# A chain of four attention and feed-forward layers: first attention with rows normalised between the sums, and another order in its prologue

## The diff under test

In the loop, DVE's `sums(b+1)` takes the number of the batch to be normalised and calls `apply(b+2)` between its first and second reduction; the call behind the sums goes away.

In the prologue:

- The three DMAs of x's first two batches, ident and ones share the semaphore x_first; spare_slot is issued behind the mask and ident_b, and const_loaded counts ident_b, spare_slot and gates. DVE, ACT and PE wait for x_first = 3 x 16.
- The key bias bk0 is laid out as two columns for each pair of heads (zeros in the other head's half), so one matmul over 128 rows takes the place of two over 64, and all biases land in bank 4; DVE copies them with one instruction.
- PE makes keys 0 and 1 right behind the transposes, then the first half of wvo0, keys 2 to 5, scores(0), keys 6, the second half of wvo0, keys 7, the bias row, keys 8.
- DVE copies the first half of G0 before the two `apply`, the second behind them, then the biases and the first half of wvo0; the row ids follow; the second half of wvo0 stands between softmax(0) and sums(0), the bias row behind sums(0).
- ACT copies G0 before it copies xnT; its copies of wvo0 stand behind keys 1 and behind the third exponential; the tanh of the gates stands behind keys 5.
- POOL converts the mask behind the two first rstd.

```diff
@@ PE, tensor_attn0 @@
+            def value_weights(half):
+                if half == 0:
+                    pe.wait_ge(wvo0_loaded, 4 * 16)
+                    pe.wait_ge(xnT_done, 2)
+                else:
+                    pe.wait_ge(prep0_act_done, 3)
+                    pe.wait_ge(prep0_dve_done, 5)
+                for j in range(4):
+                    for r in range(2):
...
             for j in range(8):
-                for r in range(2):
-                    p = slice(64 * r, 64 * r + 64)
-                    m = pe.matmul(bank[4 + r][:, j:j + 1], wq0[p, j, :], bk0[p, j:j + 1], start=True, stop=True)
+                m = pe.matmul(bank[4][:, 2 * j:2 * j + 2], wq0[:, j, :], bk0[:, j, :], start=True, stop=True)
             m.then_inc(prep0_in_psum, 1)
-            pe.wait_ge(const_loaded, 5 * 16)
+            pe.wait_ge(x_first, 3 * 16)
             for b in range(2):
                 pe.wait_ge(xn_done, b + 1)
                 pe.transpose(bank[6][:, b * 128:(b + 1) * 128], xn[:, b, :], ident[:, :]).then_inc(xnT_in_psum, 1)
...
+            pe.wait_ge(ctx_loaded, 16)
+            pe.wait_ge(prep0_act_done, 2)
+            pe.wait_ge(prep0_dve_done, 2)
+            keys(0)
+            keys(1)
+            value_weights(0)
+            for n in range(2, 6):
+                keys(n)
+            pe.wait_ge(prep0_dve_done, 4)
+            pe.wait_ge(pool_ready, 3)
+            pe.wait_ge(const_loaded, 3 * 16)
+            scores(0)
+            keys(6)
+            value_weights(1)
+            keys(7)
             for j in range(8):
                 pe.matmul(bank[7][0:1, 0:D], bv0[:, j:j + 1], wo0[:, j, :], start=(j == 0), stop=False)
             pe.matmul(bank[7][0:1, 0:D], ones_row[:, 0:1], bo0[:, :], start=False, stop=True).then_inc(prep0_in_psum, 1)
-            pe.wait_ge(ctx_loaded, 16)
-            pe.wait_ge(prep0_act_done, 2)
-            pe.wait_ge(prep0_dve_done, 4)
-            for n in range(6):
-                keys(n)
-            pe.wait_ge(pool_ready, 3)
-            scores(0)
-            for n in range(6, 9):
-                keys(n)
+            keys(8)
@@ DVE, vector_attn0 @@
-            def sums(b):
+            def sums(b, norm=None):
                 u = b % 2
                 for c, (lo, hi) in enumerate(HEADS0):
+                    if c == 1 and norm is not None:
+                        apply(norm)
                     dve.wait_ge(exp_done, 3 * b + c + 1)
...
-            dve.wait_ge(x_first, 16)
+            dve.wait_ge(x_first, 3 * 16)
             stats(0, 0, 0)
             stats(1, 1, 1)
+            key_weights(0)
             apply(0)
             apply(1)
-            dve.wait_ge(const_loaded, 5 * 16)
+            key_weights(1)
+            dve.wait_ge(prep0_in_psum, 3)
+            dve.tensor_copy(beta0[:, :], bank[4][:, 0:H0]).then_inc(prep0_dve_done, 2)
+            value_weights(0)
+            dve.wait_ge(const_loaded, 3 * 16)
             dve.wait_ge(pool_ready, 2)
             dve.tensor_copy(row_ids, spare_slot[:, :]).then_inc(ids_written, 1)
...
+            softmax(0)
+            value_weights(1)
+            sums(0)
             dve.wait_ge(prep0_in_psum, 6)
             dve.tensor_copy(bias0[:, :], bank[7][0:1, 0:D]).then_inc(prep0_dve_done, 1)
-            softmax(0)
-            sums(0)
...
                 if j < B:
-                    sums(j)
-                if b + 2 < B:
-                    apply(b + 2)
+                    sums(j, b + 2 if b + 2 < B else None)
@@ ACT, scalar_attn0 @@
+            act.wait_ge(x_first, 3 * 16)
+            for half in range(2):
+                act.wait_ge(prep0_in_psum, half + 1)
+                act.activation(G0[:, 8 * half:8 * half + 8:2, :], ...
             act.wait_ge(xnT_in_psum, 2)
             turned_x(0, bank[6][:, 0:128])
             turned_x(1, bank[6][:, 128:256])
...
             act.wait_ge(prep0_dve_done, 4)
-            for n in range(6):
+            keys(0)
+            keys(1)
+            value_weights(0)
+            for n in range(2, 6):
                 keys(n)
+            act.wait_ge(const_loaded, 3 * 16)
+            act.activation(tg[:, :], gates_in[:, :], ACT.Tanh).then_inc(tanh_done, 1)
             exps(0, 0)
             keys(6)
             exps(0, 1)
+            exps(0, 2)
+            value_weights(1)
             keys(7)
-            exps(0, 2)
             keys(8)
             values(0)
@@ POOL, gpsimd_attn0 and block.gpsimd @@
             rstd(0, 0)
             rstd(1, 1)
+            pool.wait_ge(mask_loaded, 16)
+            pool.tensor_scalar(mask_bias[:, :, :], mask_u8[:, :, :], -MASKED, MASKED, ALU.mult, ALU.add).then_inc(pool_ready, 1)
             pool.wait_ge(prep0_in_psum, 3)
...
-            pool.wait_ge(mask_loaded, 16)
-            pool.tensor_scalar(mask_bias[:, :, :], mask_u8[:, :, :], -MASKED, MASKED, ALU.mult, ALU.add).then_inc(pool_ready, 1)
             gpsimd_attn0(pool)
@@ block.scalar, DMAs issued by ACT @@
             act.dma_start(X[:, 0:2, :], t["x"][:, 0:2, :]).then_inc(x_first, 16)
-            act.dma_start(ident[:, :], t["ident"]).then_inc(const_loaded, 16)
-            act.dma_start(ones[:, :], t["ones"]).then_inc(const_loaded, 16)
-            act.dma_start(spare_slot[:, :], t["spare_slot"]).then_inc(const_loaded, 16)
+            act.dma_start(ident[:, :], t["ident"]).then_inc(x_first, 16)
+            act.dma_start(ones[:, :], t["ones"]).then_inc(x_first, 16)
             act.dma_start(mask_u8[:, :, :], t["mask"]).then_inc(mask_loaded, 16)
             act.dma_start(ident_b[:, :], t["ident_b"]).then_inc(const_loaded, 16)
+            act.dma_start(spare_slot[:, :], t["spare_slot"]).then_inc(const_loaded, 16)
             act.dma_start(gates_in[:, :], t["gates"]).then_inc(const_loaded, 16)
             act.dma_start(bv0[:, :], t["bv0"]).then_inc(wvo0_loaded, 16)
             act.dma_start(bo0[:, :], t["bo0"]).then_inc(wvo0_loaded, 16)
-            act.wait_ge(const_loaded, 5 * 16)
-            act.activation(tg[:, :], gates_in[:, :], ACT.Tanh).then_inc(tanh_done, 1)
             scalar_attn0(act)
```

More of the change, by code:

```diff
@@ L126, in build @@
         bq0 = sb("bq0", [128, 8])
-        bk0 = sb("bk0", [128, 8])
+        bk0 = sb("bk0", [128, 8, 2])
         bv0 = sb("bv0", [128, 8])
@@ L614, in logits @@
                 return pe.matmul(LOGITS0, xnM[:, :], wg0[:, :], start=True, stop=True)
+            def value_weights(half):
[7 more added lines that the diff above has]
+                    for r in range(2):
+                        p = slice(64 * r, 64 * r + 64)
+                        m = pe.matmul((bank[6], bank[5])[r][:, j * 128:(j + 1) * 128], wv0[p, 4 * half + j, :], wo0[p, 4 * half + j, :],
+                                      start=True, stop=True)
+                m.then_inc(prep0_in_psum, 1)
             pe.wait_ge(wqk0_loaded, 4 * 16)
@@ L937, in values, with value_weights @@
                 act.activation(flat(vv0[:, b % 2, 0:4, :]), ring0_bank("va", b)[:, :], ACT.Copy).then_inc(vv_act_done, 1)
+            def value_weights(half):
+                act.wait_ge(prep0_in_psum, half + 4)
+                act.activation(wvo0[:, 8 * half:8 * half + 8:2, :], bank[6][:, :].rearrange("p (j d) -> p j d", d=D), ACT.Copy).then_inc(prep0_act_done, 1)
+            act.wait_ge(x_first, 3 * 16)
+            for half in range(2):
+                act.wait_ge(prep0_in_psum, half + 1)
+                act.activation(G0[:, 8 * half:8 * half + 8:2, :], bank[2 * half][:, :].rearrange("p (j d) -> p j d", d=D), ACT.Copy).then_inc(prep0_act_done, 1)
             act.wait_ge(xnT_in_psum, 2)
@@ L941, in scalar_attn0 @@
             turned_x(1, bank[6][:, 128:256])
-            for half in range(2):
-                act.wait_ge(prep0_in_psum, half + 1)
-                act.activation(G0[:, 8 * half:8 * half + 8:2, :], bank[2 * half][:, :].rearrange("p (j d) -> p j d", d=D), ACT.Copy).then_inc(prep0_act_done, 1)
-            for half in range(2):
-                act.wait_ge(prep0_in_psum, half + 4)
-                act.activation(wvo0[:, 8 * half:8 * half + 8:2, :], bank[6][:, :].rearrange("p (j d) -> p j d", d=D), ACT.Copy).then_inc(prep0_act_done, 1)
             act.wait_ge(prep0_dve_done, 4)
-            for n in range(6):
+            keys(0)
+            keys(1)
+            value_weights(0)
+            for n in range(2, 6):
                 keys(n)
+            act.wait_ge(const_loaded, 3 * 16)
+            act.activation(tg[:, :], gates_in[:, :], ACT.Tanh).then_inc(tanh_done, 1)
             exps(0, 0)
@@ L2593 @@
         "bq0": a["L0_xattn_bq"].reshape(8, 128).T,
-        "bk0": a["L0_xattn_bk"].reshape(8, 128).T,
+        "bk0": np.einsum("jrk,rs->rkjs", a["L0_xattn_bk"].reshape(8, 2, 64), np.eye(2, dtype=np.float32)).reshape(128, 8, 2),
         "bv0": a["L0_xattn_bv"].reshape(8, 128).T,
```

18 lines of the change are left out of this document (7 added, 11 removed).

## The program it belongs to

```python
def _L0_xattn_ref(q_in, k_in, v_in, mask, wq, bq, wk, bk, wv, bv, wo, bo):   # 16 heads of 64
    q = einsum('bsd,hdk->bhsk', q_in, wq) + bq
    k = einsum('bsd,hdk->bhsk', k_in, wk) + bk
    v = einsum('bsd,hdv->bhsv', v_in, wv) + bv
    scores = einsum('bhsk,bhtk->bhst', q, k) / sqrt(64)
    scores = where(mask, scores, -1e9)
    attn = softmax(scores, axis=-1)
    out = einsum('bhst,bhtv->bhsv', attn, v)
    return heads_side_by_side(out) @ wo + bo
...
x = x + tanh(g_xattn[0]) * _L0_xattn_ref(layernorm(x), ctx_1024, ctx_1024, mask, ...)
x = x + tanh(g_ffn[0]) * _L0_ffn_ref(layernorm(x), ...)
```

## Baseline

| | us |
|---|---|
| median of 3 runs | 797.06 (792.36 to 799.18) |
| the profiled execution | 798.87 |
| its span, first to last instruction | 796.5 |
| prologue of the first attention, to the first scores of the loop | 45.78 |
| period of the loop (iteration to iteration, in the middle) | 13.84 |
| mean granted clock of TensorE, whole span | 0.884 |

### Its profile

How to read it: one execution, slowest core, us unless ns; L and a number is a source line. 1 busy time by engine, 2 the same in 40 slices (tenths; PEclk the granted TensorE clock), 3 DMA queues, 4 the chain that set the end, 5 groups by cost and what they waited for, 6 DMA issues and landing times.

```text
span 796.5 us, 14168 instructions
## 1 busy us (share of the span) xinstructions
PE 629.6 (79%) x5413; PEld 420.5 (53%) x5413; DVE 455.9 (57%) x1244; ACT 325.3 (41%) x700; POOL 216.0 (27%) x407
## 2 busy tenths in 40 slices
PE   3889999999988596553685879989888878857687
PEld 3656565666656384421454525554555555534674
DVE  2266576676767412779666455536666666165362
ACT  1354435353433241534231422313676676512154
POOL 2032323334253446400112212421252511020210
PEclk9999999999999698656797779999899999755789
DMA  7840000000000253000000040203020300020001
GB/s 241 226 163 1 1 1 1 1 7 8 1 9 19 90 159 112 0 0 1 1 0 1 0 109 15 78 7 103 5 77 21 91 7 6 3 107 0 2 0 54
DMA packets 33604, 34.50 MB, mean 43 GB/s; under 512 B 8730, under 2 KB 29506, under 8 KB 32962
## 3 DMA queue, kind: packets, MB, share of 16 engines
q1 hardware_dynamic: 31072, 31.02, 13.4%
q0 software_dynamic: 1024, 2.11, 0.8%
q10 hardware_dynamic: 1442, 0.48, 0.3%
HBM read 19.62 MB, written 5.26 MB: 31 GB/s over the span
## 4 chain that ended last, share of the span: by engine, by line
PE 51%; DVE 18%; issue 12%; ACT 11%; POOL 4%; DMA 1%; POOLq 0%; DVEq 0%; ACTq 0%; SPq 0%
PE bank L1616 5%; PE bank L1859 5%; PE bank L591 4%; PE bank L547 4%; PE bank L1874 3%; ACT area_a L927 3%; PE bank L1661 3%; PE bank L1907 2%; ACT area_a L901 2%; PE bank L525 2%; PE bank L2287 2%; PE bank L534 2%; POOL y_tokens L1197 2%; DVE mx L2010 2%; ACT area_a L920 2%
## 5 line engine op out<-in xcount | busy, mean ns | idle before, releaser
L2010 DVE TENSOR_REDUCE mx<-bank 128x4 f32<-128x512 f32 (+1 forms) x128 | 71.0, 581 | 39.7 <-PE bank L1867 39.3
L2078 ACT ACTIVATE area_a<-bank 128x512 f32<-128x512 f32 (+1 forms) x128 | 73.7, 597 | 39.2 <-PE bank L1874 37.8
L927 ACT ACTIVATE area_a<-bank,beta 128x154 f32<-128x154 f32 x128 | 42.0, 413 | 85.9 <-PE bank L516 85.8
L591 PEld LDWEIGHTS bank<-area_a 128*128 128x128 f32 x384 | 46.7, 191 | 24.7 <-issue 24.7
L1006 POOL TENSOR_TENSOR area_a<-area_a,rs 128x512 f32<-128x512 f32 (+1 forms) x48 | 40.9, 879 | 60.6 <-DVE rs L741 60.6
L591 PE MATMUL bank<-area_a 128*128 128x128 f32 x384 | 53.5, 283 | 0.0
L746 DVE COPY area_a<-bank 128x512 f32<-128x512 f32 x32 | 22.1, 689 | 42.1 <-PE bank L525 21.1
L1237 POOL TENSOR_TENSOR g_veps<-g_mv,eps 128x4 f32<-128x4 f32 x20 | 4.0, 201 | 152.5 <-DVE g_mv L1232 152.5
L1616 PE MATMUL bank<-area_a 128*128 128x512 f32 x80 | 43.1, 668 | 0.2 <-DVE area_a L1714 0.2
L516 PE MATMUL bank<-ctx_flat,area_a 128*128 128x154 f32 x256 | 41.4, 296 | 2.3 <-ACT area_a L927 2.2
L516 PEld LDWEIGHTS bank<-ctx_flat,area_a 128*128 128x128 f32 x256 | 36.3, 190 | 10.3 <-issue 7.1
(11 more groups left out here) (360 smaller groups left out, 1513.8 us busy)
## 6 DMA issues: line engine op xcount, KB each, us to landing
area_a<-xn_area SPq DMA_DIRECT2D x48, 128.0 KB, 2.7
area_b<-in_w SPq DMA_DIRECT2D x16, 256.0 KB, 4.9
f<-in_f SPq DMA_DIRECT2D x1, 2048.0 KB
area_a<-in_f SPq DMA_DIRECT2D x1, 2048.0 KB, 7.9
area_b<-xn_area SPq DMA_DIRECT2D x6, 308.0 KB, 5.6
area_a<-in_rows SPq DMA_DIRECT2D x10, 128.0 KB, 2.7
x_slots<-xn_area SPq DMA_DIRECT2D x1, 1032.0 KB, 7.4
area_a<-x_slots SPq DMA_DIRECT2D x8, 129.0 KB, 2.4
```

The costliest lines, as they stand in the source:

```text
L591: m = pe.matmul(WO, eT0[:, i, :], vv0[:, b % 2, i, :], start=(i == 0), stop=(i == 11))
L927: m = act.activation(kk0[:, g % 2, h, :], src[:, (h - lo) * 2 * T:(h - lo + 1) * 2 * T], ACT.Identity, bias=beta0[:, h:h + 1])
L2010: dve.tensor_reduce(mx3[:, b % 2, aux, heads3(half, 1 - odd)], SCORES_RING3[j % 2][:, 0:4 * n].rearrange("p (h k) -> p h k", k=n), AX.X, A ...
L2078: act.activation((ea3 if aux else em3)[:, heads3(half, odd), :], EXP_RING3[j % 2][0:T if aux else 128, :].rearrange("p (h q) -> p h q", q= ...
```

## Measured

The edit saved 3.0% of the run time.

The changed kernel takes 772.53 us in the median of 4 runs (768.92 to 774.28); the kernel before took 796.64 beside it (792.36 to 799.18). The ratio is 0.9697, 95% interval 0.9642 to 0.9752. The profiled execution took 768.92 (span 766.7). Some executions of a kernel, two of e12's among them, run some per cent slower whatever its edit: medians and ranges here are over all runs, ratios leave those out.

The account below looks back on a forecast made before the run. TensorE (PE), busy 79% of the span, was taken as the bound. Prologue 8.1 plus loop 16.9 gave 25.0 us off 798.87, so 773.9, or 772.1 from the median 797.06; forecast 773, range 767 to 779.

Parts of the forecast that it names:

- The loop, 16.9: First attention's loop: PE's wait for the normalised row goes, 16.9 us gained over 14 iterations, bounds 13.3 and 17.5.
- All three terms: Loop gain's parts: 1.4 us for the first iteration, 11 x 1.2, and 2 x 1.15 where DVE is behind.
- rstd being last in the final iteration: Last loop iteration: rstd written at 232.74 is the last input ready, row at about 233.05, 1.15 us gained.
- What is late next: Loop, after the move: ACT's copy has 0.4 us to spare; sums, reciprocal and POOL's normalisation slip about 0.2.
- Keys at 15.3: Prologue: keys(0) start on PE at 15.3 instead of 28.84; the second apply could delay them up to 1.2 us.
- the bias product: Prologue, PE: 16 instructions in place of 32 take 1.7 us instead of 3.44, ending at 14.4.
- Keys to scores(0), 8.4: Prologue: six key batches plus the first half of the value weights take 8.4 us; scores(0) at 23.7.
- scores(0) to the loop, 13.95: Prologue's end, PE: scores, later keys, second value-weight half and bias row take 13.95 us; scores(1) at 37.65.
- No new wait: Rival for the loop: ACT's copy or rstd 0.6 us late per iteration, 782; 15% together with late bv and bo.
- bv and bo: Prologue DMAs: land near 16.5, before PE's 17.1; late, 3.0 us lost; 15% together with a new loop wait.
- the granted clock in the loop: Rival: TensorE's clock falls in the denser loop, so the kernel is slower, 826 at a share of 0.3; 4%.
- One thing taken to be without cost: Prologue: row ids written at about 20.3, not 18.7; SP's later transfers start about 1.6 us later, at no cost.

Follow-up runs that it names:

- e12: The changed kernel with 20 warm-up matmuls ahead of the key weights and POOL's mask conversion waiting for the second apply; median 771.97 us, ratio 0.9658.
- e6: The changed kernel with the key-bias product in its former form, 32 matmuls of 64 rows into two banks; one run took 768.64 us.
- e8: The changed kernel with the loop's normalised row ahead of DVE's first sum; median 774.59 us, ratio 0.9691.
- e9: e3 plus eight more matmuls behind the bias product and POOL's mask conversion waiting for the second apply; median 769.64 us, ratio 0.9643.
- e3: The changed kernel with 20 matmuls of 128 x 512 on a constant ahead of the key weights; median 769.84 us, ratio 0.9626.
- e5: The kernel before with 20 matmuls of 128 x 512 on a constant ahead of the key weights; ratio 0.9985.
- e7: The changed kernel with POOL's 1.82 us memset moved right behind the second rstd, beside DVE's second apply; run once, 777.01 us.
- e4: The changed kernel with the loop's normalised row behind DVE's second sum, before the third; median 774.67 us, ratio 0.9704.
- e11: e9 without POOL's wait for the second apply: the warm-up and the eight matmuls alone; median 771.96 us, ratio 0.9666.
- e2: The changed kernel with the loop's edit undone, so the prologue's edits alone; median 789.15 us, ratio 0.9900.
- e10: The changed kernel again, unedited, on the chip of e9; median 772.54 us, ratio 0.9666.

## Review

### Why the prediction was right, and where two of its terms were not

773.0 was forecast and 772.53 measured. The loop is right by its own steps, the prologue by luck: its errors cancel.

*The loop, 16.9 against 16.34.* The gains of the 14 iterations, L525 to L525 in the two timelines, are 1.34 for the first (1.4 forecast), 11 of 1.16 to 1.18 (1.2) and two of 1.08 (1.15). All three terms are a little high. In the first two, L525 starts 0.31 behind L572, where 0.22 had been put; between L575 and it stand 0.20 (the 0.17 that PEld's row above gives to issue), not 0.11. In the two of 1.08, the ninth iteration and the last, the row was done later behind rstd than the forecast's 0.31 (in the last 0.39: from 209.48 to 209.87), as the instruction took 0.35 there and not 0.27. The place of the row between the sums and rstd being last in the final iteration (the one wait left, 0.66) stand as foreseen. What is late next was right too: nothing, since the reciprocal (84.31) and POOL's normalisation (84.64) start 0.6 and 0.95 behind L575, and PE waits for neither.

*Keys at 15.3; they came at 16.65.* The DMAs, stats, rstd and the second row (14.4 forecast, 14.87 measured) held. The term that failed is the bias product, "16 instructions in place of 32, so 1.7": it took 3.57, as e6 shows, because a pair of the old ones already shared its time.

*Keys to scores(0), 8.4; it took 9.36.* The first twelve keys were priced at 1.8, from rows behind 28 us in the kernel before, where PE ran at its upper level; here it ran at the lower, 3.29. In e8 and e9, at the upper level throughout, that stretch is 7.12.

*scores(0) to the loop, 13.95; it took 11.71.* The reverse: the second half of the value weights, 2.09, and the bias row, 3.37, were priced from rows where PE ran at the lower level, and took 1.09 and 1.84 to the next start behind 29 us. Together 2.5 less; the other pieces 0.3 more.

So scores(0) were 2.31 late and the rest 2.24 short, and scores(1) came at 37.72 against 37.65. Of the 2.31, 1.35 is the late start of the keys, which the bias product made. The other 0.96 and the 2.24 have one step behind them: each instruction was given its duration from wherever it stood before, though PE's rate changed in between and the change moves work across that point. The windows' 1.00 hid it; the durations did not: a matmul of 128 columns took 3.37 / 16 = 0.21 in the bias row of before, and takes 0.89 / 8 = 0.11 in the loop (L591 in the chain above).

*The rivals.* No new wait came in the loop, bv and bo were in time (PE has no idle time ahead of L627), and the granted clock in the loop window 181 to 195 us is 1.00 with PE busy for all of it:

```profile
181.00:195.00 14.00, 14.00 (x94) 9.83 (x93) 11.23 (x34) 7.22 (x21) 4.82 (x8) 1.00 0.00 1
```

So the denser loop does not bring the clock down; in e3, e5, e7 and e12 it fell in or just behind pauses of PE, in e4 with only a short one before it. One thing taken to be without cost moved more than foreseen: the row ids were written at 22.62, not at 20.3. No run shows a cost of it: what lies behind the attention stays within the 556 to 565 above.

### What to carry to other kernels

Where the bound engine waits in each iteration for one short instruction of another, look for the earliest place in that engine's list at which its inputs are ready; a place just before the bound engine arrives is enough, and one that is 0.2 late is paid in every iteration though the list of waits hardly shows it. Before pricing work that moves across a stage, compare one instruction form's mean duration in both places: here a factor of two was the clock, and it went with the place and the execution, not with the work. Halving a count of matmuls that use half of the rows each saves nothing where they already ran in pairs.

### What the runs showed of the hardware that was not expected

- The granted clock is 1.00 in the windows of a program's first 20 us although PE runs at half its rate there (twelve keys in 3.29, against 1.81 in e11). Only behind a fall that the trace holds (e3, e4, e5, e7, e12) does it stand near 0.5 beside the same durations. Ahead of the first change that a trace holds, it can't be relied on. The Trainium skill, "TensorE: Matmul & The Clock Gate", section "Part 1: The HAM clock gate", says that the engine starts at 1.2 GHz, that work releases it and that the moment varies from run to run; the durations agree with all three. The moment varies by more than the half microsecond given there: during the bias product, before 15.1 us, in e4, e7 and e8, during the value weights, from 19.8 us on, in the changed kernel, e2, e6 and e10. The section also warns that the trace's clock events can be unreliable; of that these traces show only the 1.00 at the program's start.
- PE lost its upper level behind an idle stretch of 1.34 us and 0.30 of work (e3), behind two of 1.11 and 0.41 (e12), and within one of 1.87 (e7); with the first of these filled, and one of 0.36 left, it kept it (e9, e11), but in e4 it lost it with one of 0.36 alone.
- The same prologue reached the upper level during the bias product in three profiles and kept it in one of them (e8); against the profiles that reached it during the value weights that is worth up to 3.4 us at scores(0).
- Beside a GpSimd memset, which only writes, a DVE normalisation took 1.5 us longer (e7).
